# Storing the kept x into the output early, and letting the last transfer add to it

**Trace summary.** One profiled execution on the slowest core, in us unless ns is written; L12 is line 12 of the kernel. 1 busy time (PEld: TensorE's weight loads), 2 busy tenths in 40 slices (PEclk: granted clock), 3 DMA queues, 4 the chain that ended last, 5 costly groups with the idle time before them and its releaser, 6 DMA issues.

```text
span 791.4 us, 18629 instructions
## 1 busy us (share of the span) xinstructions
PE 701.3 (89%) x5479; PEld 585.8 (74%) x5479; DVE 520.6 (66%) x1392; ACT 366.6 (46%) x669; POOL 318.3 (40%) x380
## 2 busy tenths in 40 slices
PE   4879899899977898999999999999999999977940
PEld 3767787787775786889789899998899888963420
DVE  4478788888774775675766556665566655632994
ACT  2646776676663442543244334443334433321574
POOL 4000355535645312367743334443334433230575
PEclk9889999989887899999999999999999999997985
DMA  7255356435325222112142333322232113119512
GB/s 241 88 207 185 112 132 187 137 79 161 83 85 183 64 85 62 49 30 81 47 154 86 102 102 108 91 91 70 75 109 82 48 50 95 42 40 375 236 80 106
DMA packets 47469, 87.82 MB, mean 111 GB/s; under 512 B 18002, under 2 KB 31635, under 8 KB 45971
## 3 DMA queue, kind: packets, MB, share of 16 engines
q1 hardware_dynamic: 37842, 66.04, 25.7%
q0 software_dynamic: 9536, 20.59, 8.5%
HBM read 54.73 MB, written 31.88 MB: 109 GB/s over the span
## 4 chain that ended last, share of the span: by engine, by line
PE 63%; DVE 18%; DMA 7%; issue 6%; POOL 3%; ACT 2%; POOLq 0%; DVEq 0%; ACTq 0%; SPq 0%
PE banks L461 16%; PE banks L462 16%; PE banks L463 16%; DMA stage<-in_L_ffn_W 5%; PE banks L842 2%; DVE st L1366 2%; PE banks L942 2%; DVE W L1517 2%; DVE X L1437 2%; PE banks L867 2%; PE banks L831 2%; PE banks L1079 1%; PE banks L850 1%; DMA X<-xf_rows,tb 1%; DVE st L1740 1%
## 5 line engine op out<-in xcount | busy, mean ns | idle before, releaser
L1293 ACT ACTIVATE X<-banks,b1T,tab 128x256 f32<-128x256 f32 x312 | 159.0, 561 | 245.4 <-PE banks L463 209.2
L730 POOL DMA_INDIRECT y_rows<-X,tb x78 | 83.4, 1070 | 236.0 <-DVE X L1690 219.9
L461 PE MATMUL banks<-X,W 128*128 128x256 f16 x624 | 171.7, 275 | 6.5 <-DVE X L1676 3.2
L463 PE MATMUL banks<-X,W 128*128 128x256 f16 x624 | 171.7, 275 | 0.0
L462 PE MATMUL banks<-X,W 128*128 128x256 f16 x624 | 171.6, 275 | 0.0
L461 PE MATMUL banks<-W,stage 128*128 x624 | 170.2, 273 | 0.9 <-issue 0.5
L462 PE MATMUL banks<-W,stage 128*128 x624 | 170.2, 273 | 0.0
L463 PE MATMUL banks<-W,stage 128*128 x624 | 170.1, 273 | 0.0
L1669 DVE SCALAR_TENSOR_TENSOR stage<-X,tab,stage 128x512 f16<-128x512 f32 x156 | 117.4, 752 | 5.6
L1667 DVE TENSOR_SCALAR stage<-X,tab 128x512 f16<-128x512 f32 x156 | 76.4, 490 | 48.9 <-ACT X L1293 44.7
L1685 DVE SCALAR_TENSOR_TENSOR X<-banks,tab,zone 128x512 f32<-128x512 f32 x39 | 29.3, 751 | 102.5 <-PE banks L463 102.0
(11 more groups left out here) (247 smaller groups left out, 1144.4 us busy)
## 6 DMA issues: line engine op xcount, KB each, us to landing
stage<-in_L_ffn_W SPq DMA_DIRECT2D x16, 1024.0 KB, 6.4
u_rows<-b2b SPq DMA_DIRECT2D x16, 512.0 KB, 4.7
W<-y_rows SPq DMA_DIRECT2D x8, 1024.0 KB, 14.4
X<-in_L_attn_x SPq DMA_DIRECT2D x8, 512.0 KB, 4.1
xf_rows<-zone SPq DMA_DIRECT2D x8, 512.0 KB, 2.9
b2b<-u_rows SPq DMA_DIRECT2D x8, 512.0 KB, 4.1
W<-u_rows SPq DMA_DIRECT2D x8, 512.0 KB, 9.8
out<-W SPq DMA_DIRECT2D x8, 512.0 KB, 2.6
```

Of the source, the lines that this page charges most:

```text
L461: pe.matmul(o, lh, rh, start=first, stop=False)
L463: return pe.matmul(o, ll, rh, start=False, stop=last)
L730: g.indirect_dma_start(out=y_rows, out_offset=bass.IndirectOffsetOnAxis(ap=tb[:, j % ROWS, h, 1:2], axis=0), in_=y32[:, j % 2 * HALVES + h ...
L1293: a.activation(h32[:, m % 2, r * BT:(r + 1) * BT], PS[m][:, r * BT:(r + 1) * BT], ACT.Gelu, bias=b1T[:, bass.ds(e * NH + 2 * m + r, 1)], s ...
```

**Starting point.**

- measured, median of 3: 792.77 us
- the profiled execution's own time: 793.19 us
- its span: 791.4 us
- busy share of the span: PE, DVE, ACT, POOL: 89%, 66%, 46%, 40%
- the tail: last `y_rows` load to the end: about 717 to 791.4 us
- DVE, ACT, POOL busy in 750 to 760 us (10 us): 9.79, 6.43, 8.02 us
- the same in 780 to 792 us (12 us): 3.26, 2.85, 4.68 us
- the eight stores to `out`: first and last issued: 746.7, 788.4 us

**Reference program.**

```python
def reference(L0_attn_x, ...):
    ...
    def _L0_ffn_ref(x, W1, b1, W2, b2, gate_W, shared_W, shared_b, gamma, beta):
        ...
        out = 0.5 * jax.nn.gelu(flat @ shared_W + shared_b, approximate=False)
        for e in range(n_exp):
            h = jax.nn.gelu(flat @ W1[e] + b1[e], approximate=False)
            out = out + combine[:, e:e + 1] * (h @ W2[e] + b2[e])
        mean = out.mean(axis=-1, keepdims=True)
        var = ((out - mean) ** 2).mean(axis=-1, keepdims=True)
        out = (out - mean) * jax.lax.rsqrt(var + LN_EPS) * gamma + beta
        return out.reshape(*x.shape[:-1], out.shape[-1])
    x = L0_attn_x
    x = x + _layernorm(_L0_attn_ref(_layernorm(x, axis=-1), ...), axis=-1)
    x = x + _layernorm(_L0_ffn_ref(_layernorm(x, axis=-1), ...), axis=-1)
    return x
```

**Change tried.** The DRAM buffer `x1_rows` goes. Every attention step stores its x (now all 8 batches) into `out` itself, by the same kind of transfer of SyncE. The four fetches of x during the expert blocks go too, and so do GpSimd's eight additions of x. In their place GpSimd starts the last transfer of each batch, which adds `to` to what `out` already holds (`accum_op=ALU.add`); SyncE's eight plain stores at the end go.

```diff
@@ -59,7 +59,6 @@
 
     xf_rows = dram("xf_rows", [TOK, 2 * D], F16)
     u_rows = dram("u_rows", [TOK, D], F32)
-    x1_rows = dram("x1_rows", [RING, P, T * D], F32)
     table = dram("table", [SLOTS, 4], I32)
     y_rows = dram("y_rows", [PAIRS + SLOTS, D], F32)
     away = dram("away", [AWAY, P, WE], F16)
@@ -243,7 +242,6 @@
         u_back = [sem(f"u_back{k}") for k in range(2)]
         u_gelu = sem("u_gelu")
         g_stored = sem("g_stored")
-        tail_done = sem("tail_done")
         stored = sem("stored")
         xf_low_ready = sem("xf_low_ready")
         xf_high_ready = sem("xf_high_ready")
@@ -424,13 +422,6 @@
         def x_tile(b, t):
             return X[:, (b % RING) * T + t, :]
 
-        def x_kept(b):
-
-            if b >= RING:
-                return x_rows(b)
-            home, at0 = ((b2b, b * T * D), (zone, E * D + (b - 2) * T * D))[b >= 2]
-            return home[:, at0:at0 + T * D].rearrange("p (t d) -> p t d", d=D)
-
         def rows(buf, b):
             return buf[:, b * T:(b + 1) * T, :]
 
@@ -532,11 +523,11 @@
 
             def store_x1(b):
                 sp.wait_ge(x1_ready, T * (b + 1))
-                sp.dma_start(x1_rows[b], x_rows(b).rearrange("p t d -> p (t d)")).then_inc(x1_stored, 16)
+                sp.dma_start(outrows[b], x_rows(b).rearrange("p t d -> p (t d)")).then_inc(x1_stored, 16)
 
             def step(s):
                 leaving, i, nxt = tokens(s - 1), expert(s), expert(s + 1)
-                if leaving is not None and leaving < RING:
+                if leaving is not None:
                     store_x1(leaving)
                 if leaving is not None:
                     store_xf(leaving)
@@ -575,6 +566,7 @@
             for j in range(2, ROWS):
                 load_rows(j)
             store_u(B - 2)
+            store_x1(B - 1)
             store_xf(B - 1)
             sp.wait_ge(mixT_ready, B)
             sp.dma_start(lngb[:, 0, :], lng.partition_broadcast(P)).then_inc(tail_rows_in, 16)
@@ -597,11 +589,6 @@
                 sp.wait_ge(u_gelu, b + 1)
                 sp.wait_ge(g_stored, 16 * b)
                 sp.dma_start(ubv[b], ug[b % 2]).then_inc(g_stored, 16)
-
-            def fetch_x(b):
-                sp.wait_ge(g_stored, 16 * B)
-                sp.wait_ge(blocks_ready, 2)
-                sp.dma_start(x_kept(b).rearrange("p t d -> p (t d)"), x1_rows[b]).then_inc(tail_rows_in, 16)
 
             for j in range(ROWS, NB):
                 if j == EARLY:
@@ -613,8 +600,6 @@
                     fetch_u(n // 2)
                 if 3 <= n < 2 * B + 3 and n % 2 == 1:
                     store_g((n - 3) // 2)
-                if 0 <= n - 2 * B - 3 < RING:
-                    fetch_x(n - 2 * B - 3)
 
             def load_u(b):
                 sp.dma_start(rows(tu, b).rearrange("p t d -> p (t d)"), ubv[b]).then_inc(tail_in[b], 16)
@@ -631,9 +616,7 @@
                 load_y(b)
                 if b + 2 < B:
                     load_u(b + 2)
-            for b in range(B):
-                sp.wait_ge(tail_done, b + 1)
-                sp.dma_start(outrows[b], rows(to, b).rearrange("p t d -> p (t d)")).then_inc(stored, 16)
+            sp.wait_ge(x1_stored, 16 * B)
             sp.wait_ge(stored, 16 * B)
 
 
@@ -763,19 +746,20 @@
                     write_slots(B - 2 + (j - 4) // 2, j % 2 * 2)
                     write_slots(B - 2 + (j - 4) // 2, j % 2 * 2 + 1)
 
-            g.wait_ge(tail_rows_in, 16 * (2 + RING))
+            g.wait_ge(tail_rows_in, 16 * 2)
 
             def add_beta(b):
                 g.wait_ge(tail_gamma, b + 1)
                 g.tensor_tensor(rows(to, b), rows(to, b), lngb[:, 1, :].unsqueeze(1).broadcast_to([P, T, D]), ALU.add).then_inc(tail_beta, 1)
 
-            def add_x(b):
+            def add_out(b):
                 g.wait_ge(last_normed, T * (b + 1))
-                g.tensor_tensor(rows(to, b), rows(to, b), x_kept(b), ALU.add).then_inc(tail_done, 1)
-
+                g.dma_start(outrows[b], rows(to, b).rearrange("p t d -> p (t d)"), accum_op=ALU.add).then_inc(stored, 16)
+
+            g.wait_ge(x1_stored, 16 * B)
             for s in range(B + 3):
                 if 0 <= s - 3:
-                    add_x(s - 3)
+                    add_out(s - 3)
                 if 0 <= s - 1 < B:
                     add_beta(s - 1)
 
@@ -1723,7 +1707,7 @@
 
             v.tensor_copy(whole, ident[:, :]).then_inc(tail_idents, 1)
             v.tensor_scalar(half, ident[:, :], 0.5, None, ALU.mult).then_inc(tail_idents, 1)
-            v.wait_ge(tail_rows_in, 16 * (2 + RING))
+            v.wait_ge(tail_rows_in, 16 * 2)
 
             def inner_stats(b):
                 for t in range(T):
```

**After the run.** Change in run time: +0.84%.

The changed kernel takes 798.3 us (median of 11 runs, 795.33 to 801.72), the kernel before 792.07 us (median of 11). The ratio is 1.0084, with a 95% interval of 1.0061 to 1.0107: by the ratio some 6.6 us slower. The profiled execution has a span of 796.7 us, against 791.4 us.

What follows compares the result with a forecast made beforehand. The prediction took VectorE's chain to bound the tail. Some 2.5 us won before a slower last landing left -0.5 us there, with about +0.5 us elsewhere: 792.8 us, range 789.5 to 797.5.

Steps and rivals of the forecast that it cites:

- VectorE sets the pace, not GpSimd, so halving GpSimd's work gains nothing while batches follow each other: Tail: batches follow VectorE's chain every 6.17 us; GpSimd's two additions take 4.7 us, so only the last batch can gain.
- The beta of the last batch starts 1.3 us earlier, and the last outer norm ends 1.3 us earlier: Last batch: a transfer issue of about 1 us replaces the x addition; outer norm ends near 784.7 instead of 785.97.
- After the outer norm an issue of 1.1 us and a landing of 4.5 to 6 us: End of tail: GpSimd's issue, until 785.8, replaces the 2.34 us addition; the adding transfer ends near 791, against 791.4.
- Adding transfers may queue behind each other: Tail, strongest way to slower: at 12 us each, eight give 842 us; one slow last, 801; slower by over 1%: 0.11.
- The early half costs about 0.5 us, and the four fetches that go win nothing: Ahead of the tail: four 512 KB stores moved into attention steps 5 to 8 cost about 0.5 us; removed fetches gain nothing.

**Why the prediction failed.**

The prediction was 792.8 us, 789.5 to 797.5, with 0.86 for a change within 1%. The measured 798.3 us lies outside the range; the change is within 1% (ratio 1.0084), but slower by more than its uncertainty, where about no change was forecast.

**The main cause.** About 4 of the 6.6 us are waits of VectorE for GpSimd in the tail. VectorE's small multiplication of 128x4 numbers by -1 (the kernel's `mid`, one for each batch) fell into GpSimd's addition of beta and waited for its end. Before, GpSimd added x (2.34 us) and then beta; mid came just as the addition of x ended, between the two, and took 0.17 to 0.21 us in six batches of eight. With the transfer's issue in the place of that addition, beta follows the start of the instruction ahead of it after 0.59 instead of 2.30 us, and mid comes inside it: 0.73 to 0.77 us in four batches, 1.49 in one, 2.02 in the last but one. The eight mids took 6.86 us instead of 2.50. Each long one ended 0.03 to 0.04 us behind a beta.

Two runs show this from both sides. With mid made by a reduction with negation, which took 0.16 us inside the same beta, the changed kernel's tail (from its first sum on TensorE to the end) fell from 77.7 to 73.6 us and its ratio to the kernel before from 1.0084 to 1.0033 (1.0003 to 1.0063); the same edit in the kernel before measured 0.9993 (0.997 to 1.0016), where 4 us would be 0.995. With mid left as it was and GpSimd's order turned round, beta first, mid took 0.17 to 0.20 us, the tail fell to 72.7 us and the ratio to 1.0007 (0.9985 to 1.0029). The Trainium skill, on the page "SBUF — State Buffer", section "Who interferes with whom", states a rule for this: a VectorE instruction in a mode that uses two ports, which a `tensor_scalar` can enter, and a GpSimd instruction share a pair of ports; whichever issues first holds it, and "the other **fully blocks**" until that one is through. The same section says that a `tensor_reduce` on trn2 never contends. The trace agrees with both: the long mids ended with a beta, and the reduction took 0.16 us beside one.

**"VectorE sets the pace, not GpSimd, so halving GpSimd's work gains nothing while batches follow each other."** Right that it gained nothing, wrong to treat the two engines as independent. This is the step that failed. I compared 4.7 us of GpSimd work with a period of 6.17 us and stopped there. GpSimd's work off the chain still set when VectorE got through an instruction of 0.17 us, and the period went to 6.73 us. The trace of before gave hints: two mids of 0.52 and 0.84 us with the same shape as those of 0.17, which ended with additions of x, and a last multiplication by gamma of 1.59 us where the others took 1.19 or 1.20, begun 0.5 us ahead of the end of a beta. No run tried what the latter waits for.

**"The beta of the last batch starts 1.3 us earlier, and the last outer norm ends 1.3 us earlier."** Neither happened. Beta came 1.7 us nearer to the instruction ahead of it, as reckoned. But VectorE had fallen behind by then, and counted from the first sum of the tail this beta started 1.7 us later (780.50 - 719.04 = 61.46 us instead of 777.36 - 717.56 = 59.80). The mid of the batch before took 2.02 us inside it. The last outer norm ended after 789.89 - 719.04 = 70.85 us instead of 785.97 - 717.56 = 68.41: 2.4 us later, not 1.3 us earlier. This is 3.7 us of the miss. The gain was there underneath: with mid made by the reduction, the changed kernel's last outer norm ended after 786.39 - 719.64 = 66.75 us, 1.7 us earlier than in the kernel before, and 1.1 us earlier than in the kernel before with the same form of mid (790.72 - 722.88 = 67.84).

**"After the outer norm an issue of 1.1 us and a landing of 4.5 to 6 us."** The measured time lies in this range, in part by luck, as no row stood behind the range. From the end of the outer norm to the end of the span it is 796.7 - 789.89 = 6.8 us, against 5.4 before and some 6.3 in the prediction's sum. The issue took 0.86 us, and from its start the rest took 6.5 us. With the addition taken out of the transfer that was 4.0 us. So the adding transfer cost more at the end than the removed addition of 2.34 us saved, by 1.4 us net.

**"Adding transfers may queue behind each other."** Rightly held unlikely: their landings took 5.6 us at most, below the spacing of 6.7 us, and with beta put first the kernel was level with the one before while all eight still added.

**"The early half costs about 0.5 us, and the four fetches that go win nothing."** The second part agrees with the traces: from the first to the last gelu the expert blocks took 429.3 us before, 428.2 in the changed kernel, and 428.4 in a run that kept the fetches. The cost was probably put too low. With all eight x stored into the output by the attention steps, and the tail as before, the ratio was 1.0048 (1.0024 to 1.0072), 0.6 us of it in the tail: about 3.2 us. With the tail's difference (3.8 us, 0.48%) taken off, the changed kernel leaves 0.36% for it, 2.8 us, and with GpSimd's order turned round it leaves 0.21%, 1.7 us (its tail is 1.1 us shorter than before). Each of the three is uncertain by some 1.8 us, from the interval of its ratio. In the traces any such cost lies ahead of the expert blocks, whose first gelu starts at 267.4 us before and at 270.0 us in the changed kernel. Its cause stays open. Code that is the same up to the tail started this gelu at 273.4 us in another trace, so one trace cannot show it. The clock granted to TensorE in the first 265 us was 0.90 in the trace of before, and 0.88 both in the changed kernel's and in that other one; no run separates the clock from the stores. Without the four added stores the changed kernel still measured 1.0071 (1.0045 to 1.0098), which settles nothing. Whether the place written to matters (the output instead of an internal buffer) was not tried.

So the sum reads: 4.1 us of waits at mid, less 1.7 us that the change wins up to the last outer norm once they are gone, and 1.4 us from the adding last transfer, which make the 3.8 us of the tail and are read from the traces; and some 2.8 us ahead of the tail (1.7 to 3.2 by the three estimates), not explained.

**What to carry to other kernels.**

Before taking work off an engine that is not the bottleneck, look at what its instructions will stand beside once they come earlier. When an instruction of the bottleneck engine varies in duration for one shape (here 0.17 to 0.84 us before the change), suspect a wait inside it, and look for an instruction on the other engine that ends at the same moment (here GpSimd's addition). The order of two instructions on the engine that has time to spare, or another form of the small one, can be worth more than the work removed: here 6 us by the ratios and 4 us.

**What the runs showed of the hardware.**

- A `tensor_scalar` of 128x4 fp32 numbers from SBUF to SBUF waited up to 1.9 us (2.02 us in all, 0.17 alone) for a GpSimd `tensor_tensor` of 128x1024; a `tensor_reduce` with negation, same input and output, took 0.16 us beside it. Single columns (128x1) of the same operation (`DVE cf`, 0.45 us for 3) kept their time beside it as well.
- An adding transfer of 512 KB issued by GpSimd took 0.88 us of it, and landed in 5.5 us (median in the tail); a plain one took 0.56 us and landed in 2.9 us. The 128x1024 addition right behind the adding one took 2.66 us instead of 2.35, beginning about 0.3 us before the issue's end.
